# Attention stage of a transformer block: another order of the turns, another bank for the weights' transposes, two whole-chunk products for the first normalised rows, eps on GpSimd

## The edit

Five things change. (1) In each turn TensorE, ScalarE, VectorE and GpSimd take their steps in another order. The router of a chunk moves to the next turn, the scores of a chunk are split into its two sequences with the next chunk's rows between them, and first rows run one chunk further ahead. The stage's loops on TensorE and ScalarE have one turn more. (2) The weights' transposes (`comb_rows`) of chunks 0 to 5 write bank 1, the bank of the key side's product, and those of chunks 6 and 7 stay in bank 5. (3) The first norm's rows are made by two VectorE products over the whole chunk, a subtraction and a multiplication with broadcast operands, in place of four operations of one tile each. (4) The additions of eps and the negated mean move from VectorE to GpSimd. (5) The addition of 1e-8 becomes a ninth column of the sum of the six weights, and the routing has one step less.

```diff
 NSH = 2
-ROUTE_STEPS = 10
+ROUTE_STEPS = 9
 LIST = E + 2
...
         masked = sb("masked", [P, TPC, E + 8 - TOPK])
-        top = sb("top", [P, TPC, 8])
+        top = sb("top", [P, TPC, 9])
         rest = sb("rest", [P, TPC, E + 8 - TOPK])
...
         wqk_ready = sem("wqk_ready")
-        var_done = [sem(f"var{n}_done") for n in (1, 2)]
+        centred = sem("centred")
         rstd_done = [sem(f"rstd{n}_done") for n in (1, 2)]
...
         attn_ps = [bank[3], bank[4]]
-        combT_ps, logit_ps, o_ps = bank[5], bank[6], bank[7]
+        combT_ps, logit_ps, o_ps = [bank[1]] * (NC_ - 2) + [bank[5]] * 2, bank[6], bank[7]
...
-                pool.wait_ge(var_done[k], c + 1)
+                pool.wait_ge(mean_done[k], c + 1)
+                if k == 1:
+                    nc.gpsimd.tensor_scalar(neg_mean[:], mv[1][:, :, 0], -1.0, None, ALU.mult)
+                    wait(pool, xn_done[1], c)
+                link(nc.gpsimd.tensor_scalar(veps[k][:], mv[k][:, :, 1], EPS, None, ALU.add))
                 nc.gpsimd.tensor_tensor(rstd[k][:], veps[k][:], half_neg[:], ALU.pow).then_inc(rstd_done[k], 1)
...
             deviation(0, 0)
+            deviation(0, 1)
+            gate_values(0)
             for i in range(NC_ + 2):
+                if i >= 2:
+                    split_rows(i - 2)
                 if i + 1 < NC_:
-                    deviation(0, i + 1)
+                    gate_values(i + 1)
+                if 1 <= i <= NC_:
+                    deviation(1, i - 1)
+                if i + 2 < NC_:
+                    deviation(0, i + 2)
                 if i >= 4:
                     combine(i - 4)
-                if 1 <= i <= NC_:
-                    deviation(1, i - 1)
-                if i < NC_:
-                    gate_values(i)
-                if i >= 2:
-                    split_rows(i - 2)
             combine(NC_ - 2)
...
                     wait(act_e, pT_mm, BPC * (c - 1) + q + 1)
-                    wait(act_e, x2_done, c)
+                    wait(act_e, rsum_done, c)
                     for r, w in enumerate((slice(0, P), slice(P, SW))):
...
                     act_e.wait_ge(comb_out[c % 2], 16 * (c // 2 + 1 - c % 2))
-                nc.scalar.activation(combT[:, c % 2, :], combT_ps[0:E, :], ACT.Copy,
+                nc.scalar.activation(combT[:, c % 2, :], combT_ps[c][0:E, :], ACT.Copy,
                                      accum_out=comb_sum[:, c:c + 1]).then_inc(combT_done, 1)
...
             nc.scalar.activation(wqk[:], bank[3][:, 0:D], ACT.Copy, scale=float(D) ** -0.5).then_inc(wqk_ready, 1)
-            for i in range(NC_ + 2):
-                if i < NC_:
-                    modulated_rows(i)
+            modulated_rows(0)
+            key_side(0)
+            for i in range(NC_ + 3):
                 if 1 <= i <= NC_:
                     probabilities(i - 1)
+                if i >= 3:
+                    router_tanh(i - 3)
+                if 1 <= i <= NC_:
                     values(i - 1)
                     transposed_probabilities(i - 1)
-                if i < NC_:
-                    key_side(i)
-                if i >= 2:
+                if 2 <= i < NC_ + 2:
                     normalised(i - 2)
-                if i >= 2:
+                if i + 1 < NC_:
+                    modulated_rows(i + 1)
+                if 2 <= i < NC_ + 2:
                     expert_rows(i - 2)
-                if i >= 2:
-                    router_tanh(i - 2)
-                if i >= 4:
-                    comb_rows(i - 4)
+                if i >= 5:
+                    comb_rows(i - 5)
+                if i + 1 < NC_:
+                    key_side(i + 1)
             for c in range(NC_):
...
                 wait(pe, gT_done, c)
+                wait(pe, combT_done, c - 5)
                 nc.tensor.matmul(g_ps[:], wqk[:], hT[c % 2][:], start=True, stop=True).then_inc(g_mm, 1)
...
-            def scores(c):
-                if c == 0:
+            def scores(c, q):
+                if c == 0 and q == 0:
                     keep_warm(WARM_GAP)
...
-                for q in range(BPC):
-                    wait(pe, pT_done, BPC * (c - 1) + q + 1)
+                wait(pe, pT_done, BPC * (c - 1) + q + 1)
...
             def second_rows(c):
-                wait(pe, combT_done, c - 2)
                 wait(pe, h2T_done, c)
...
                 pe.wait_ge(comb_done, c + 1)
-                pe.wait_ge(h2T_done, min(c + 3, NC_))
+                if c < NC_ - 2:
+                    pe.wait_ge(gT_done, min(c + 6, NC_))
+                else:
+                    pe.wait_ge(h2T_done, NC_)
                 wait(pe, combT_done, c)
                 for t in range(TPC):
-                    ins = nc.tensor.transpose(combT_ps[0:E, t * P:(t + 1) * P], comb[:, t, :], ident[:])
+                    ins = nc.tensor.transpose(combT_ps[c][0:E, t * P:(t + 1) * P], comb[:, t, :], ident[:])
                 ins.then_inc(combT_mm, 1)
...
-            for i in range(NC_ + 2):
-                if i < NC_:
-                    first_rows(i)
+            first_rows(0)
+            key_side(0)
+            for i in range(NC_ + 3):
+                if i >= 3:
+                    router(i - 3)
                 if 1 <= i <= NC_:
                     values(i - 1)
+                    transposed_probabilities(i - 1)
+                if 1 <= i <= NC_:
+                    attention_out(i - 1)
                 if i < NC_:
-                    key_side(i)
-                if 1 <= i <= NC_:
-                    transposed_probabilities(i - 1)
-                    attention_out(i - 1)
-                if i >= 2:
+                    scores(i, 0)
+                if i + 1 < NC_:
+                    first_rows(i + 1)
+                if 2 <= i < NC_ + 2:
                     second_rows(i - 2)
+                if i >= 5:
+                    comb_rows(i - 5)
+                if i + 1 < NC_:
+                    key_side(i + 1)
                 if i < NC_:
-                    scores(i)
-                if i >= 2:
-                    router(i - 2)
-                if i >= 4:
-                    comb_rows(i - 4)
+                    scores(i, 1)
...
                     comb_rows(COMB_BEFORE[c])
+                if c == 0:
+                    pe.wait_ge(combT_done, NC_ - 2)
                 gate_up(-NC_, 0, c)
...
             v.memset(grp[:, :, GROUPS:], BIG)
+            v.memset(top[:, :, 8:], 1e-8)
             link(v.memset(masked[:, :, E:], BIG))
...
                 dve.wait_ge(stats_done[k], c + 1)
+                if k == 1:
+                    wait(dve, shift_done, c)
                 for t in range(TPC):
...
-            def variance_eps(k, c):
-                dve.wait_ge(mean_done[k], c + 1)
-                if k == 1:
-                    wait(dve, xn_done[1], c)
-                if k == 1:
-                    v.tensor_scalar(neg_mean[:], mv[1][:, :, 0], -1.0, None, ALU.mult)
-                v.tensor_scalar(veps[k][:], mv[k][:, :, 1], EPS, None, ALU.add).then_inc(var_done[k], 1)
-
             def normalised_rows(c):
+                dve.wait_ge(mean_done[0], c + 1)
+                wait(dve, xnT_done[0], c)
+                v.tensor_tensor(xn[0][:], x_all[:, tiles(c), :], mv[0][:, :, 0:1].broadcast_to([P, TPC, D]),
+                                ALU.subtract).then_inc(centred, 1)
                 dve.wait_ge(rstd_done[0], c + 1)
-                wait(dve, xnT_done[0], c)
-                for t in range(TPC):
-                    ins = v.tensor_scalar(xn[0][:, t, :], x_all[:, TPC * c + t, :], mv[0][:, t, 0:1],
-                                          rstd[0][:, t:t + 1], ALU.subtract, ALU.mult)
-                ins.then_inc(xn_done[0], 1)
+                dve.wait_ge(centred, c + 1)
+                v.tensor_tensor(xn[0][:], xn[0][:], rstd[0][:].unsqueeze(2).broadcast_to([P, TPC, D]),
+                                ALU.mult).then_inc(xn_done[0], 1)
...
                     for t in range(TPC):
-                        ins = v.max(top[:, t, :], masked[:, t, :])
+                        ins = v.max(top[:, t, 0:8], masked[:, t, :])
                 elif step == 7:
                     for t in range(TPC):
-                        ins = v.match_replace(rest[:, t, :], top[:, t, :], masked[:, t, :], 0.0)
+                        ins = v.match_replace(rest[:, t, :], top[:, t, 0:8], masked[:, t, :], 0.0)
                 elif step == 8:
                     ins = v.tensor_reduce(wsum[:], top[:, :, 8 - TOPK:], AX_X, ALU.add)
-                elif step == 9:
-                    ins = v.tensor_scalar(wsum[:], wsum[:], 1e-8, None, ALU.add)
                 else:
...
             mean_variance(0, 0)
-            variance_eps(0, 0)
             normalised_rows(0)
...
             link(clamp(modT[:, GB, :], BATCH))
+            sum_stats(0, 1)
+            mean_variance(0, 1)
+            normalised_rows(1)
...
-                a, b, r, d = i + 1, i - 1, i - 3, i - 4
```

(53 more changed lines are left out.)

## The program it belongs to

```python
# x: (16, 256, 128) float32; D = 128, 64 routed experts of width 64, 2 shared
mod = (silu(c) @ wmod).reshape(16, 6, 1, 128)
sa, ca, ga, sb, cb, gb = (mod[:, k] for k in range(6))   # ga, gb pushed to |.| >= 0.25
h = layernorm(x) * (1 + ca) + sa
x = x + ga * causal_softmax((h @ Wq) @ (h @ Wk).T / sqrt(128)) @ (h @ Wv)
h = layernorm(x) * (1 + cb) + sb
scores = sigmoid(h @ gate_w.T) + gate_bias          # (4096, 64)
# best 4 of 8 groups by their largest score, then the best 6 experts in them
w = w / (w.sum(-1) + 1e-8)
routed = sum over experts e of comb[:, e] * ((silu(h @ eg[e].T) * (h @ eu[e].T)) @ ed[e].T)
x = x + gb * (shared expert + routed)
```

## Baseline

| | before |
|---|---|
| device time, median of 3 | 368.67 us (366.77 to 369.05) |
| profiled execution, its own time | 366.13 us |
| its span | 364.3 us |
| PE busy over the span | 330.8 us (91%) |
| VectorE (DVE) busy | 311.0 us (85%) |
| ScalarE (ACT) busy | 214.9 us (59%) |
| GpSimd (POOL) busy | 222.1 us (61%) |

### Its profile

The page is one execution under the profiler, slowest core; times in us unless marked ns, Lnnn a source line. Parts: engine busy times, 40 slices in busy tenths (PEclk is TensorE's granted clock), DMA queues, the critical chain, the costliest instruction groups (busy, mean ns, idle before and its releaser), DMA issues.

```text
span 364.3 us, 6276 instructions
## 1 busy us (share of the span) xinstructions
PE 330.8 (91%) x1623; PEld 251.5 (69%) x1623; DVE 311.0 (85%) x872; ACT 214.9 (59%) x452; POOL 222.1 (61%) x226
## 2 busy tenths in 40 slices
PE   8778868888668999999999999999999999999993
PEld 4567657776555667777777777777777777777661
DVE  3776799997796579999999999999999999999564
ACT  1355877666757756565665656565656656565441
POOL 3122366554474568685868777686858687877440
PEclk9999999999969999999999999999999999999998
DMA  4470000000001689192939476674939393855034
GB/s 130 129 186 0 3 1 14 17 1 18 14 16 30 149 162 211 34 216 57 213 76 184 102 150 136 116 169 83 196 56 226 80 198 77 175 113 117 0 104 130
DMA packets 24598, 37.26 MB, mean 102 GB/s; under 512 B 9968, under 2 KB 20352, under 8 KB 21248
## 3 DMA queue, kind: packets, MB, share of 16 engines
q1 hardware_dynamic: 24576, 37.00, 46.4%
HBM read 33.82 MB, written 3.17 MB: 102 GB/s over the span
## 4 chain that ended last, share of the span: by engine, by line
POOL 37%; issue 24%; PE 14%; ACT 11%; DVE 8%; DMA 3%; POOLq 1%; SPq 0%; ACTq 0%; DVEq 0%
POOL weighted L483 29%; ACT xn L521 3%; POOL wd_lo L493 2%; POOL gu_lo L491 2%; DVE hidden L1054 2%; ACT hid_hi L599 2%; ACT probs L548 2%; PE bank L805 2%; PE bank L763 2%; POOL gu_lo L489 2%; PE bank L689 1%; DMA ga_all<-ga_dram 1%; POOL rstd L420 1%; DMA x_all<-x 1%; PE bank L709 1%
## 5 line engine op out<-in xcount | busy, mean ns | idle before, releaser
L483 POOL TENSOR_TENSOR weighted<-silu,comb_b 128x512 f32<-128x512 f32 x104 | 135.4, 1302 | 58.9 <-ACT silu L584 58.7
L584 ACT ACTIVATE silu<-bank 128x512 f32<-128x512 f32 x112 | 67.0, 598 | 46.3 <-PE bank L787 45.9
L785 PE MATMUL bank<-h_hi,gu_lo 128*128 128x512 f32 x224 | 93.4, 417 | 0.3 <-issue 0.2
L1059 DVE TENSOR_TENSOR hid_lo<-hidden,hid_hi 128x512 fp32r<-128x512 f32 x98 | 81.6, 833 | 11.0 <-ACT hid_hi L599 3.2
L786 PE MATMUL bank<-h_lo,gu_hi 128*128 128x512 f32 x224 | 88.7, 396 | 0.0
L787 PE MATMUL bank<-h_hi,gu_hi 128*128 128x512 f32 x224 | 88.6, 395 | 0.0
L599 ACT CAST hid_hi<-hidden 128x512 fp32r<-128x512 f32 x98 | 61.0, 622 | 46.1 <-DVE hidden L1054 45.7
L1054 DVE TENSOR_TENSOR hidden<-bank,weighted 128x512 f32<-128x512 f32 x104 | 70.6, 679 | 6.9 <-POOL weighted L483 6.7
L1066 DVE TENSOR_TENSOR acc<-bank,acc 128x512 f32<-128x512 f32 x106 | 71.5, 675 | 0.1
L785 PEld LDWEIGHTS bank<-h_hi,gu_lo 128*128 128x128 f32 x224 | 42.2, 188 | 24.5 <-DVE hidden L1054 12.9
L787 PEld LDWEIGHTS bank<-h_hi,gu_hi 128*128 128x128 f32 x224 | 42.2, 188 | 10.2
(11 more groups left out here) (168 smaller groups left out, 484.4 us busy)
## 6 DMA issues: line engine op xcount, KB each, us to landing
comb_b<-comb_dram SPq DMA_DIRECT2D x52, 512.0 KB, 6.9
x_all<-x SPq DMA_DIRECT2D x8, 256.0 KB, 6.7
out<-y SPq DMA_DIRECT2D x8, 256.0 KB, 2.3
gu_raw<-w_gu SPq DMA_DIRECT2D x28, 64.0 KB, 4.0
comb_dram<-combT SPq DMA_DIRECT2D x8, 128.0 KB, 2.3
wd_raw<-w_down SPq DMA_DIRECT2D x26, 32.0 KB, 3.2
ga_all<-ga_dram SPq DMA_DIRECT2D x1, 768.0 KB, 6.3
wmod_sb<-wmod SPq DMA_DIRECT2D x1, 384.0 KB, 3.4
```

The costliest lines, as they stand in the source:

```text
L483: nc.gpsimd.tensor_tensor(weighted[c % 2][:], silu[c % 2][:], comb_b[u][:, chunk_cols(c)], ALU.mult).then_inc(weighted_done, 1)
L584: nc.scalar.activation(silu[c % 2][:], gate_ps[c % 2][:], ACT.Silu).then_inc(silu_done, 1)
L785: nc.tensor.matmul(dst[:], gu_lo[u][:, half, :], hi, start=True, stop=False)
L1059: v.tensor_tensor(hid_lo[c % 2][:], hidden[c % 2][:], hid_hi[c % 2][:], ALU.subtract).then_inc(low_done, 1)
```

## Measured

The edit cost 1.5% of the run time.

The changed kernel takes 373.7 us (median of 4 runs, 372.66 to 374.69), the kernel before 368.3 us in the same comparison. The ratio is 1.0152, with a 95% interval from 1.0104 to 1.02: slower by 1.5%, where 358.5 us was forecast. The profiled execution of the changed kernel took 372.66 us with a span of 370.9 us, against 366.13 us and 364.3 us before.

The account below looks back on a forecast made before the run. The prediction took VectorE's load and a 10.75 us ring of waits through ScalarE and TensorE as the bounds. A turn of 9.3 us saves 1.45 us in about seven turns, 10 us, giving 358.5 us (352.5 to 364.5).

Parts of the forecast that it names:

- The turn falls towards VectorE's load.: In each turn: with the ring opened, 10.75 us should fall towards VectorE's 10.2 us, itself reduced by 1.25 to about 8.95.
- The new order opens the ring.: Waits from second norm's rows on ScalarE through the router's product on TensorE, 10.75 us; later use of both opens it.
- The long tail stays nearly as it is.: Behind the last chunk: the tail was forecast nearly unchanged, later passes untouched, so the 10 us gain carries to the end.
- The extra work on GpSimd: Three small operations moved off VectorE, each occupying perhaps half its length there: 0.25 us saved together in a turn.
- The two products: First rows on VectorE: two products of 512 columns estimated at 1.4 us instead of 1.94, 0.5 us saved.
- The removed addition of 1e-8: Weights' sum in VectorE's routing: one step fewer, counted as 0.498 us saved in a turn.
- The way to the other side: Split scores and GpSimd steps wait on each other; turn stays 10.75 us or grows 0.3; 371 us; slower by over 1%: 0.03.

## Review

### Why the prediction was wrong

**The main cause.** The load that the change took off VectorE was not the limit, and its new order lengthened the chains of waits between the engines, above all behind the last chunk. With the first normalised rows in two whole-chunk products and one routing step less, and nothing else changed, the kernel took 367.99 us against 367.89. In the changed kernel, from the last residual to the shared expert's first product it took 15.86 us, against 11.16 before, and TensorE then ran four groups of shared products at half the clock instead of one. In the profiled executions it was only 0.75 us late at the last residual, 5.45 us late at that first product, and 6.6 us late at the end. The times bear part of this out. One kernel had its tail put back as far as possible (chunk 5's weights' transposes in bank 5, the last deviation and chunk 5's combine ahead of the splits, the last chunk's statistics right behind its residual) and the weights' transposes of each turn moved behind the key side. It took 370.9 us in the median, and the longest of its nine executions stayed below the shortest of the changed kernel (371.73 against 372.66 us). So 2.85 of the 5.4 us between the medians are shown to belong to these two orders together. How they are shared out is not shown: with chunk 5's combine taken ahead of the last split, and nothing else, it took 372.5 us, with the tail put back alone 371.8 us and with the transposes alone moved 373.0 us, against 373.7, all differences within or near the spread.

Nearly 3 us stay open. Eps and the negated mean on GpSimd are one candidate, as they cost 2.6 us in the old order (370.58 against 367.99 us). But in the new order, putting them back on VectorE alone gave 372.95 against 373.7 us, inside the spread, and no run took them out of the repaired new order. The clock is another. Near 18 us it dipped in six of the eight profiled executions in the new order (not in that of the changed kernel itself) and in none of the three in the old order, two of which dipped between 24 and 60 us instead. With the dip chunk 2's key product comes about 1.7 us later. What the dips cost the medians is not shown.

**"The turn falls towards VectorE's load."** This is the step that failed. VectorE was busy 9.47 us of 10, and the prediction took that as the floor under the turn and its relief as a gain. With the two whole-chunk products and the shorter routing alone, in the old order, the kernel took 367.99 against 367.89 us; with eps and the negated mean on GpSimd as well, VectorE had 25.8 instead of 27.35 us of work between 65 and 97 us, and the turns there stayed at 10.6 to 10.7 us. So a busy share of 95% went with a turn that something else set. The trace before already had a ring through ScalarE and TensorE, 10.75 us long, on the chain of waits; the prediction named it and then assumed that the new order opened it.

**"The new order opens the ring."** The step of that ring, the second norm's rows on ScalarE, is gone from the chain of waits in the full turns, but two other rings closed. The first goes from the expert rows through GpSimd's split, gate values and two deviations to VectorE's first rows, to their transposes and the modulated rows, and back to the expert rows, because ScalarE now takes the modulated rows ahead of the expert rows: 10.76 us. The second goes over bank 1, as the key side's product waits for a copy behind the expert rows: 11.6 us. So the turns with routing in them took 11.3 to 12.3 us where 9.3 was forecast and 10.65 was had before. Only the early turns were shorter (9.1 to 9.5 us against 9.6 to 11.8), partly because routing starts one turn later. That put the kernel 4.0 us ahead at chunk 4. The later turns gave 3.3 us of it back, and the stretch from the last key product to the last residual another 1.5. With the weights' transposes behind the key side the last full turn fell to 10.5 us. With the split moved to the end of GpSimd's turn a third ring of 13.2 us formed and the kernel took 378 us.

**"The long tail stays nearly as it is."** It got 4.7 us longer. Behind the last residual there is no next chunk to fill a wait, so each step taken later in an engine's queue is time: VectorE's last mean and variance stood behind more routing steps, GpSimd had eps and the negated mean ahead of the power, chunk 5's combine stood behind the last split, and the shared expert's first product waited for the copy out of bank 1. The combine was ready to run when VectorE finished at 107.15 us and started at 109.24 us, when the split ended. The Trainium skill's page "TensorE: Matmul & The Clock Gate" says, in its section "Architectural detail: the array is 16× 32×32, not 1× 128×128", that the queues of ScalarE and VectorE are strictly first in, first out, and that of GpSimd for each of its cores. These rows agree: the combine was ready for 2.1 us and ran only behind the split.

**The extra work on GpSimd was counted as free.** Three small operations were moved there with the remark that they free about 0.25 us of VectorE. At their shortest they take 0.23 to 0.25 us each on GpSimd, in the changed kernel up to 0.92 us, with waits between them. In the old order they stand ahead of the gate values, on which TensorE's product of the values waits; in the new one they stand ahead of the power, on which the next rows wait. In the old order the negated mean and eps put 0.62 us ahead of that product in a turn, and the kernel took 370.58 us with them and 367.99 us without. That the moved work costs is shown; that it costs through this product alone is not. Over four early turns, from chunk 1's key product to chunk 5's, the trace with them took 45.52 us and the one without 44.48, 1.0 us more and not 4 x 0.62 = 2.5.

**Sizes.** The two products were put at 1.4 us for 1.94 us. They took 1.59 us in the changed kernel, and 0.824 + 0.966 = 1.79 us in the old order between 30 and 105 us, so 0.15 to 0.35 us were saved and not 0.5. With both and with eps and the negated mean moved, in the old order, VectorE's work fell by 1.6 us in three turns, 0.5 us a turn where 1.25 was forecast. The removed addition of 1e-8 has a mean of 0.498 us only because it was sometimes held up (median 0.169, longest 0.925 us), so what the step itself costs is about 0.17 us.

**The way to the other side** was described rightly in kind: queues in which the GpSimd steps ahead of the first rows and the split scores wait on each other. Its price, 371 us, was 2.7 us too low: it let a turn grow by 0.3 us, where the full turns reached 11.3 to 12.3 us, and it left the tail out. The chance of 3% given to any slowdown over 1% was far too small for a mechanism whose steps could have been followed in the diff, queue by queue.

### What to carry to other kernels

When engines hand over in a ring, a busy share of 95% does not make an engine the limit; look for the step that comes back in the chain of waits after one turn, and for a new order write down, queue by queue, what stands ahead of each step in the new program, until a step meets itself. Do the same for the last chunk alone, where nothing hides a wait: here 4.7 of 6.6 us were lost there. A bank or buffer that is shared to free another one also ties its two users' queues together, so put the copy that frees it behind what the next user does not need.

### What the runs showed of the hardware

The power on GpSimd, over 4 columns, takes 1.01 to 1.02 us every time in the kernel before, and up to 1.44 us in the changed one. These are the lines of the two kernels on that operation (shortest, median and longest ns, first and last start), before:

```profile
L420 POOL TENSOR_TENSOR rstd<-var_eps,half_neg x16: 1007/1007/1023, 7.2 to 99.3; 128x4 f32<-128x4 f32 x16
```

and after:

```profile
L424 POOL TENSOR_TENSOR rstd<-var_eps,half_neg x16: 1037/1040/1444, 7.7 to 101.9; 128x4 f32<-128x4 f32 x16
```

The longest one starts just behind VectorE's whole-chunk subtraction, which reads two tensors:

```profile
63.50 0.68 DVE L945 TENSOR_TENSOR xn<-x_all,mean_var 128x512 f32<-128x512 f32 x1
...
63.63 1.44 POOL L424 TENSOR_TENSOR rstd<-var_eps,half_neg 128x4 f32<-128x4 f32 x1
```

The other long one, 1.33 us at 73.73 us, runs beside VectorE's 128x256 operation on the scores at 73.76 us. And the product that follows the subtraction takes 1.22 us when it starts beside GpSimd's combine (65.11 and 65.06 us), 0.69 us without. The Trainium skill's page "SBUF — State Buffer" says, in its section "SBUF: two separate sides", that a VectorE operation with two SBUF inputs and a GpSimd operation that reads SBUF contend for one shared pair of ports, which the one that starts first holds for its whole instruction. The long durations agree that the two can hold each other up. That the one that starts first holds the pair for its whole instruction is not what the rows show: a power at 40.92 us and a subtraction at 41.03 us ran side by side and took their usual 1.04 and 0.69 us, and the same pair did so again at 75.62 and 75.79 us. So a product with two tensor inputs can lengthen the very GpSimd step that its successor waits for, but does not always.

The clock of TensorE also fell earlier, near 18 us, in some executions and not in others of nearly the same program. These are the windows of the changed kernel with chunk 5's combine taken ahead of the last split, where the key product of chunk 2 starts at 29.25 us:

```profile
18.00:24.00 6.00, 5.23 (x24) 0.72 1.10 292
```

and of the changed kernel, where it starts at 27.51 us:

```profile
18.00:24.00 6.00, 4.92 (x34) 1.00 1.09 294
```

In both programs that stretch is the same. The dip towards 1.2 GHz there moves chunk 2's key product by about 1.7 us, so a difference of a microsecond or two between single executions need not be the edit's.
